# Later slots for two down products, another order of h sums, and layernorm rows on ScalarE

### What does this kernel compute?

```python
q, k, v = x @ Wq.T + bq, x @ Wk.T + bk, x @ Wv.T + bv        # 64 wide each
S_t = sigmoid(decay)[:, None] * S_before + outer(v_t, k_t)    # scan over the tokens
x = layernorm(x + x + (S_t @ q_t) @ Wo.T + bo)                # first layernorm
h = silu(x @ (w_gate / 127).T) * (x @ (w_up / 127).T)         # 3072 wide
x = layernorm(x + h @ (w_down / 127).T)                       # second layernorm
```

### What was edited?

It does five things. In the down stages of chunks 2 to 7 the products come in the order 1, 5, 6, 7, 4, 2, 3 instead of 1, 5, 2, 6, 7, 4, 3, and the waits on PSUM banks follow. In a gate block, `silu2(1)`, `silu2(2)`, `h2(1)` and `h2(2)` stand one slot earlier, `hs(0)` too; `hs(1)`, the low part of operand 5 and `hs(2)` stand in slot 13 of the block itself, and `hs(3)` in slot 2 of the next. The turn buffers 3 and 4 change places, so the first `y_copy2` waits for `h2(3)` and no longer for the low part of operand 2 and for `hs(3)`. The rows of both layernorms in chunks before the end are written by ScalarE (`activation` with Identity, scale and bias), with a small VectorE instruction (`shift`) that makes the bias. And of the 18 low parts of the next chunk's operands, the 6 of outer products 1, 6 and 7 are made by VectorE instead of GpSimd. The statistics of the very last rows also stand in another order.

```diff
 # tables
-PRD = (1, 5, 2, 6, 7, 4, 3)
+PRD = (1, 5, 6, 7, 4, 2, 3)
-          11: (14, 15), 12: (15, 17), 13: (17, 18)}
+          11: (14, 15), 12: (15, 16), 13: (16, 18)}
+XL_V = tuple(q for q in XC2 if q[0] in (1, 6, 7))
+XL_G = tuple(q for q in XC2 if q[0] not in (1, 6, 7))
-                e.wait_ge(v_dn, base + {0: 10, 1: 11, 2: 4, 3: 5, 4: 12, 5: 13}[bank] + 1)
+                e.wait_ge(v_dn, base + {0: 8, 1: 9, 2: 10, 3: 11, 4: 12, 5: 13}[bank] + 1)
-        YPN = (2, 0, 5, 4, 3, 1)
+        YPN = (2, 0, 5, 1, 3, 4)
 # ScalarE
+            def ln1(n, i):
+                s = XORD(n)[i]
+                e.wait_ge(v_nb1, n)
+                e.activation(xrow(n, s), xrow(n, s), AF.Identity, bias=nb1[:, s:s + 1],
+                             scale=sd1[:, s:s + 1]).then_inc(a_ap1, 1)
+            def ln2(c, s):
+                e.wait_ge(v_nb2, c + 1)
+                e.activation(xrow(c, s), xrow(c, s), AF.Identity, bias=nb2[:, s:s + 1],
+                             scale=sd2[:, s:s + 1]).then_inc(a_ap2, 1)
...
-                if i == 0:
-                    lo_done(e, b, 2)
-                    if n > 2:
-                        e.wait_ge(g_s, (b - NB2) * 4 + 4)
-                    else:
-                        e.wait_ge(v_s, b * 4 + 4)
+                if i == 0 and n > 2:
+                    e.wait_ge(v_h, b * 4 + 4)
+                elif i == 0:
+                    e.wait_ge(v_s, b * 4 + 4)
...
                 if k == 10:
                     z_copy(c, b, 2, 1)
+                    silu2(b, 1)
                 if k == 11:
-                    silu2(b, 1)
-                if k == 12:
                     silu2(b, 2)
                 if k == 13:
                     hi2(b, J, 4)
+                    hi2(b, J, 5)
...
+                            if c > 0 and ph == 0 and g in (14, 15, 19, 20):
+                                ln2(c - 1, {14: 0, 15: 1, 19: 2, 20: 3}[g])
+                            if n < NCH and ph == 1 and g in (23, 24, 27, 28):
+                                ln1(n, {23: 0, 24: 1, 27: 2, 28: 3}[g])
 # VectorE
+            def shift(o, mv, sd, done, at, out_count):
+                e.wait_ge(done, at)
+                e.scalar_tensor_tensor(o[:, :], mv.ap().rearrange("p (s t) -> p s t", t=2)[:, :, 0], -1.0,
+                                       sd[:, :], ALU.mult, ALU.mult).then_inc(out_count, 1)
+            def xl2(n, i):
+                p, part = XC2[i]
+                e.wait_ge(a_xc, a_xc0(n) + i + 1)
+                e.tensor_tensor(xc_target(1, p, part), xc_source(p, part), xc_target(0, p, part),
+                                ALU.subtract).then_inc(v_xc, 1)
...
+                if k == 11:
+                    h2(b, 1)
                 if k == 12:
-                    h2(b, 1)
-                if k == 13:
                     h2(b, 2)
...
+                                    for q in {4: (1,), 6: (3,), 9: (8,), 10: (11,), 11: (12, 13)}.get(ds, ()):
+                                        xl2(n, q)
...
-                                    if ds == 11:
+                                    if ds == 12:
                                         inner(n, 3)
-                                    if ds == 12:
+                                    if ds == 13:
                                         inner(n, 4)
 # GpSimd
             def tail2(c, b, J, k):
                 if k == 0:
-                    lo2(b, J, 5)
+                    lo2(b, J, 6)
                 if k == 1:
-                    hs(c, b, 1)
-                    hs(c, b, 2)
+                    lo2(b, J, 7)
                 if k == 2:
-                    lo2(b, J, 6)
+                    hs(c, b, 3)
                 if k == 3:
-                    lo2(b, J, 7)
                     lo2(b, J, 2)
-                if k == 4:
-                    hs(c, b, 3)
                 if k == 5:
                     lo2(b, J, 3)
...
+                if k == 12:
+                    hs(c, b, 0)
                 if k == 13:
-                    hs(c, b, 0)
                     lo2(b, J, 4)
+                    hs(c, b, 1)
+                    lo2(b, J, 5)
+                    hs(c, b, 2)
```

More of the change, by code:

```diff
@@ L404, in low_written @@
         def low_written(e, n, p, part):
-            e.wait_ge(g_xc, g_xc0(n) + XC2.index((p, part)) + 1)
+            if p in ZPR:
+                e.wait_ge(v_xc, v_xc0(n) + XL_V.index((p, part)) + 1)
+            else:
+                e.wait_ge(g_xc, g_xc0(n) + XL_G.index((p, part)) + 1)
         def operand_done(e, n, p, part):
@@ L1237, in scalar_program @@
                                 silu2(bs[-1][0], 3)
-                                for p in (5, 6, 7, 2, 3):
+                                for p in (6, 7, 2, 3):
                                     hi2(bs[-1][0], bs[-1][1], p)
```

68 lines of the change are left out of this document (32 added, 36 removed).

### Where does the old version spend its time?

The page is one execution under the profiler, slowest core; times in us unless marked ns, Lnnn a source line. Parts: engine busy times, 40 slices in busy tenths (PEclk is TensorE's granted clock), DMA queues, the critical chain, the costliest instruction groups (busy, mean ns, idle before and its releaser), DMA issues.

```text
span 2253.1 us, 52241 instructions; the slowest of 8 cores (2233.9 to 2253.1 us)
## 1 busy us (share of the span) xinstructions
PE 1966.7 (87%) x18379; PEld 1461.7 (65%) x18379; DVE 1364.6 (61%) x2502; ACT 699.6 (31%) x1374; POOL 978.6 (43%) x904
## 2 busy tenths in 40 slices
PE   7899898798888979899798987989879898788987
PEld 4766757476575765757658575575756757567573
DVE  6787776456665556656576564755647547476354
ACT  4422333122332233322333233331333313323132
POOL 4532457335544254542455325453255622545242
PEclk9999999998999998999999999999999999999999
DMA  8799967756565543655446544464544645436463
GB/s 204 174 236 216 216 191 231 239 182 220 184 230 200 171 169 106 235 193 180 159 141 215 195 170 139 157 230 169 199 146 141 233 171 184 141 139 216 148 204 122
DMA packets 130755, 416.67 MB, mean 185 GB/s; under 512 B 11363, under 2 KB 55908, under 8 KB 130502
## 3 DMA queue, kind: packets, MB, share of 16 engines
q1 hardware_dynamic: 108550, 348.17, 46.5%
q0 software_dynamic: 13888, 50.47, 9.3%
q10 hardware_dynamic: 8064, 14.68, 2.0%
HBM read 360.33 MB, written 71.83 MB: 192 GB/s over the span
## 4 chain that ended last, share of the span: by engine, by line
PE 53%; DVE 18%; issue 11%; POOL 8%; DMA 5%; ACT 4%; DVEq 1%; ACTq 0%; SPq 0%; POOLq 0%
PE pb L776 16%; PE pb L746 12%; PE pb L718 9%; PE pb L647 7%; PE pb L692 5%; POOL hL L1971 4%; DVE ws L1508 3%; DVE ws L1516 2%; DVE ws L1534 2%; DMA wlf_s<-wreg 2%; ACT hH L1053 1%; DMA wreg<-wguT 1%; POOL ws L1959 1%; PE pb L595 1%; DVE st L1374 1%
## 5 line engine op out<-in xcount | busy, mean ns | idle before, releaser
L746 PE MATMUL pb<-x1H,wreg 128*128 128x128 f16 x4032 | 562.2, 220 | 113.7 <-DVE ws L1508 102.4
L746 PE MATMUL pb<-x1L,wreg 128*128 128x128 bf16 x4032 | 562.4, 220 | 0.0
L718 PE MATMUL pb<-wreg 128*128 128x256 f16 (+1 forms) x3456 | 531.4, 275 | 11.9 <-ACT ws L1028 11.9
L746 PEld LDWEIGHTS pb<-x1H,wreg 128*128 128x128 f16 x4032 | 395.3, 98 | 165.1 <-issue 143.8
L1971 POOL TENSOR_TENSOR hL<-ws,hH 128x512 bf16<-128x512 f32 x252 | 294.5, 1181 | 476.2 <-ACT hH L1053 475.9
L1508 DVE TENSOR_TENSOR ws<-pb,ws 128x256 f32<-128x256 f32 x756 | 314.2, 423 | 268.2 <-PE pb L746 245.5
L776 PE MATMUL pb<-wreg,hH 128*128 128x512 f16 x1008 | 398.0, 395 | 58.2 <-POOL hL L1971 39.1
L746 PEld LDWEIGHTS pb<-x1L,wreg 128*128 128x128 f16 x4032 | 397.0, 98 | 16.4
L776 PE MATMUL pb<-wreg,hL 128*128 128x512 f16 x1008 | 397.2, 394 | 0.0
L647 PE MATMUL pb<-x1H,wreg 128*128 128x256 f16 x1344 | 307.2, 278 | 36.7 <-DMA wreg<-wgu_s 20.6
L1053 ACT CAST hH<-ws 128x512 f16<-128x512 f32 x252 | 154.7, 618 | 580.3 <-DVE ws L1534 333.1
(11 more groups left out here) (230 smaller groups left out, 2696.7 us busy)
## 6 DMA issues: line engine op xcount, KB each, us to landing
wreg<-wlf_s SPq DMA_DIRECT2D x144, 896.0 KB, 5.3
wreg<-wgu_s SPq DMA_DIRECT2D x150, 512.0 KB, 4.8
wreg<-wdn_s SPq DMA_DIRECT2D x98, 768.0 KB, 5.2
xt<-x POOLq DMA_DIRECT2D x32, 512.0 KB, 6.0
wgu_s<-wreg SPq DMA_DIRECT2D x24, 640.0 KB, 9.8
xs<-xT ACTq DMA_DIRECT2D x56, 256.0 KB, 5.3
out<-xt POOLq DMA_DIRECT2D x28, 512.0 KB, 4.7
wreg<-wguT POOLq DMA_DIRECT2D x24, 512.0 KB, 11.5
```

Source lines behind the costliest of these rows:

```text
L718: ins = e.matmul(PB[kd][:, uu * 256:(uu + 1) * 256], wreg[:, wo:wo + 128], x.bitcast(BF16) if xi else x, start=(zi == 0 and h % 8 == 0 and ...
L746: ins = e.matmul(bank[:, kd * 128:(kd + 1) * 128], wreg[:, wo:wo + 128], xsrc[:, xo:xo + 128], start=(opens and kd == 0 and k2 == 0 and xi ...
```

### How long did it take before?

| | before |
|---|---|
| median of three runs | 2247.39 us (2246.02 to 2248.12) |
| the profiled execution | 2254.6 us |
| its span on the slowest core (core 1) | 2253.1 us |
| spans of all cores | 2233.9 to 2253.1 us |
| busy: TensorE matmul | 1966.7 us, 87% |
| busy: VectorE | 1364.6 us, 61% |
| busy: GpSimd | 978.6 us, 43% |
| busy: ScalarE | 699.6 us, 31% |
| mean granted TensorE clock, core 1 | 0.961 |

### What happened to the run time?

The kernel now needs 2.6% less time.

| | before | after |
|---|---|---|
| median of four runs each | 2247.76 us | 2188.78 us (2185.81 to 2193.8) |
| ratio, with its 95% interval | 1 | 0.9741 (0.9722 to 0.976) |
| span of the slowest core of the profiled execution | 2253.1 us | 2186.5 us (core 3) |

The kernel is 59 us faster, and 2189 us was the forecast. As the experiments show, the total is right by luck: the term for h one slot up was far too small, the one for the first layernorm had the wrong sign, and a quarter of the gain per chunk is of a kind that the sum has no term for, TensorE's granted clock.

The account below looks back on a forecast made before the run. It took TensorE's work (87% busy) plus its pauses as the bound. Gains of 9.9 us in each of chunks 2 to 6 and 8.6 in chunk 7 make 58.1 us, so 2247.4 becomes 2189 us; range 2157 to 2234.

Parts of the forecast that it names:

- h one slot up: Third block of each half's gate stage: GpSimd's earlier sums shorten two pauses, gain 1.5 us per half.
- the first layernorm: Half 1 gate: rows moved to ScalarE end a 1.12 us pause, gain 1.0 us; a border row costs 0.4.
- Second layernorm: Half 0 gate: four rows moved to ScalarE end two pauses, gain 4.5 us per chunk, less 1.0 charged for ScalarE.
- Operand 5's low part: Start of each down stage: TensorE's 2.08 us wait for it shrinks by 0.3 us, twice per chunk.
- Turn buffers: Transposition in half 1's down stage: ScalarE's copies come earlier, gain 2.7 us, leaving a wait of 3 to 4 us.
- Product order and the new wait: Half 1's down stage: 3.80 us bank pause goes, about 5 us wait for ScalarE's copy appears; whole stage brings 2.5 us.
- Chunks 0 and 1: The first two chunks: put at nothing, between a gain of 6 and a loss of 4.
- The sign named first: Whole span: the inner products' waits for VectorE fall from 102.4 us to near 65.
- Low parts stretched: Down stage: VectorE's six moved low parts run longer beside GpSimd; 2216 us, or 2236 at worse stretching; chance 0.17.
- VectorE keeps up: Down stage: the 3.80 us pause goes for good and the clock stays up; 2163 us; chance 0.16.
- Slower at block borders: ScalarE's queue delays the copies at 24 borders by 1.4 us each, plus layernorm rows; 2267 us; chance 0.10.
- Nothing: Whole kernel: pauses only move from one bank to the next, within 0.2% of 2247 us; chance 0.07.

Follow-up runs that it names:

- e1: Kernel before the change, with only the second layernorm's four rows moved to ScalarE: ratio 0.998, 2243 us.
- e3: Kernel before the change, with only h, its silus, the sums and operand 5's low parts one slot up: ratio 0.9772, 2197 us.
- e2: Kernel before the change, with only the first layernorm's four rows moved to ScalarE: ratio 1.005, 2259 us.
- e6: Changed kernel with the old turn buffers and the old waits of the first turn copy and outer copies: ratio 0.9771, 2196 us.
- e7: Changed kernel with the old order of the down products and the old last rows: ratio 0.974, 2189 us.
- e9: Changed kernel with inner(3), inner(4) and ScalarE's cast of part 3c one down-stage step earlier: ratio 0.9727, 2186 us.
- e5: Changed kernel with the six outer low parts per chunk back on GpSimd: ratio 0.9737, 2189 us.
- e10: Changed kernel with ScalarE's cast of inner(4)'s result moved behind the next chunk's first copies: ratio 0.9675, 2175 us.

### Why was the prediction right, and where it was not?

- **Second layernorm, 4.5 us in half 0, less 1.0 at the border: too large.** In pauses it is 1.0 us alone (e1) and 1.7 once the sums are moved; with the clock 1.8 and 3.7. I took both pauses of the earlier trace rows as the price of the long VectorE row, because that row stood ahead of them. ScalarE's outer copy ended at 1208.5, later than the 3.46 us row (1207.6), for a reason of its own: the cast ahead of it waited 4.47 us for `hs(3)` (rows under e1). Two engines were late at one place, and taking one away left the other.
- **h and sums one slot up: sized at 1.5 us in each half, 0.3 for operand 5's low part and a part of 2.7 at the transposition; it measured 4.7, 1.9 and 2.5 (e3), in pauses alone 3.8, 3.2 and 1.3.** This is the term that was most in error. The two pauses of the third block in half 1 went as forecast (0.70 and 1.62 us are absent in e3 and after). What I missed is that the same late `hs(3)` stands behind the pauses in the second block of half 0.
- **First layernorm, +1.0 and -0.4 us: wrong in sign, it is -2.7 (e2), 1.3 of it pauses.** I charged the row at the border only. The row in slot 10 stands ahead of the copy on which `x5_second` waits, and the border cost 0.4 us more than before (1.44 against 1.02). So the half 1 gate lost 0.3 us where I had a gain of 2.1: the step that failed is the replay of ScalarE's queue, which I made for the borders only.
- **Operand 5's low part, 0.3 us twice: nothing** (2.08 and 2.12 us).
- **Turn buffers, 2.7 us and a wait of 3 to 4: right in the chunk that I read** (6.00 to 3.33); over the span the wait fell from 28.2 to 19.0 us, 1.5 for each of six, so the other chunks gave less. By e3 and e6 it is mainly the earlier sums, as the replay had it.
- **Product order and the new wait: the waits came as forecast** (the 3.80 us are gone and 5.47 come back at the chunk's start), and the stage gained 2.0 us where I had 2.5. But e3, without the new order, the new buffers and the moved low parts, has 2.5 us of gain in this stage already, so what was built for it brought nothing there. My reason was half right. VectorE's queue ends late (e7, e9), but the six low parts are not the cause of it (e5).
- **The clock: no term of the sum.** I met it in the rows of the transposition and used it for the second rival only. Per period 2.5 of the 9.8 us are not pauses: 2.9 gained in the half 0 gate, 2.0 lost in half 1's, 1.7 gained in the down stage, 0.2 lost ahead of the scan.
- **Not in the sum either:** 0.4 us per chunk ahead of the scan, where the down weights land after TensorE wants them on some cores (below). **Chunks 0 and 1** I put at nothing; up to the first transposition in chunk 1 the eight cores gained 3.1 us on average, with a spread of 14 to 19 us among them. From there to the one in chunk 2 it is 5.3 us, then 9.0, 9.9, 10.3 and 9.7, and from the last to the end 15.8, where the terms give 11.1 (2.5 + 8.6). The sum is 63 us, the difference of the mean spans (2243.2 and 2180.2).

Per chunk the forecast is 5.0 + 0.3 + 2.1 + 2.5 = 9.9 us, and the table has 8.4 - 0.4 - 0.3 + 2.0 = 9.7, or 9.8 before rounding. In pauses, which is what the forecast counted, it is 7.3. The half 0 gate was put 3.4 us too low and half 1's gate 2.4 us too high, so the agreement is luck. The agreement of the total is luck too: the medians differ by 59.0 us, the mean spans by 63, the two profiled executions by 66.6.

The sign named first, waits for VectorE near 65 us, came out at 64.6; but e3 shows that 30 of the 38 us are not the layernorm's, so a right total of a wait does not say which edit brought it. Of the other signs, the pair of pauses of the earlier trace rows left one of 1.55 us, and ScalarE's table loads stayed at three.

**The rivals.** Low parts stretched: they are stretched (mean 962 ns in the second row below, against 0.67 alone), but undoing them gives nothing (e5), so the price of this rival is zero. GpSimd had 19 instructions there in place of 25, a quarter less and not the third that I set against it. VectorE keeps up: refuted by the 5.47 us, though e10 shows that 15 of its 26 us more were to be had by moving one cast. Slower at block borders: the border waits are 0.51 us in half 0 and 1.44 in half 1, which is 0.4 more than before and under its point of 1.4 us more. It holds in small for the first layernorm alone, which does make the kernel slower (e2). Nothing: refuted by the 59 us.

The layernorm rows and the low parts by line (count, then total us, mean ns):

```profile
L939 ACT ACTIVATE xt<-xt,nb,sd 128x1024 f32<-128x1024 f32 x28 | 34.7, 1239 | 1.3 <-DVE nb L1410 1.3
...
L1490 DVE TENSOR_TENSOR wreg<-ws,wreg 128x512 bf16<-128x512 f32 x36 | 34.2, 962 | 2.4 <-ACT wreg L1012 2.4
```

### What carries over to other kernels?

When two engines are late at one place, the last-ended wait names only one of them. Before costing the removal of a long instruction, replay the queue of the other engine whose result the same consumer needs; here that was a 4.47 us wait two rows away, and the parts that were costed separately changed their order of worth. Work given to an idle engine costs by what stands behind it in that slot: the same four rows cost 2.2 us per chunk more or less by their slots alone. And a bank made free earlier buys nothing while the engine that feeds the next stage has a backlog; there the cheap move is to take the needed copy out from behind the late cast. Last, keep pauses and matmul time apart in such a table: where a long pause takes TensorE's clock down, it costs more than its own length, and two kernels with the same sum of pauses differ.
